# The recency factor of two more heads on GpSimd, and group work at other steps of the row pipeline

## The diff under test

GpSimd takes the factor for heads 0, 1, 4, 5, 6 and 7, and the matmul of line 1327 stays for heads 2 and 3 alone. `near` moves ahead of `max_parts` within a step. Splitting a piece of expert weights, on GpSimd in four of every eight rows, moves from step 5 to step 7. The backward scan moves from step 3 to step 5 on VectorE, and other work done once in a group moves by a step or two. One set of routing matmuls is cut in two.

```diff
-BY_POOL = 2
+BY_POOL = (0, 1, 4, 5, 6, 7)
...
 # GpSimd
                 for h in range(NH):
+                    if i.exists and h in BY_POOL:
+                        near(i, h)
                     if h == 0 and nxt.exists:
                         max_parts(nxt)
-                    if i.exists and h % HG < BY_POOL:
-                        near(i, h)
                     if h == 1 and done.exists:
                         deviation(done)
-                    if h == 1 and begins_group(ahead) and ahead.group > 0:
+                    if h == 2 and begins_group(ahead) and ahead.group > 0:
                         deviation_of_inputs(ahead.group)
...
-                    if h == 5 and begins_group(scan) and scan.group > 0:
+                    if h == 6 and begins_group(scan) and scan.group > 0:
                         both_averages(scan.group)
-                    if h == 5 and i.exists and 1 <= i.u <= 4:
+                    if h == 7 and i.exists and 1 <= i.u <= 4:
                         split_piece(i.first // L, i.u - 1)
...
 # ScalarE
-                    if h == 2 and begins_group(here) and here.group > 0:
+                    if h == 1 and begins_group(here) and here.group > 0:
                         normed_high(here.group)
...
-                    if h == 6 and begins_group(ahead) and ahead.group > 0:
-                        rstd_wide(ahead.group)
...
+                    if h == 5 and begins_group(ahead) and ahead.group > 0:
+                        rstd_wide(ahead.group)
...
 # VectorE
-                    if h == 0 and begins_group(here) and here.group > 0:
-                        normed_inputs(here.group)
...
-                    if h == 3 and scans:
-                        average_backward(scan.group)
                     if h == 4 and old.exists:
                         o_normed(old)
+                    if h == 5 and scans:
+                        average_backward(scan.group)
                     if h == 6 and done.exists:
                         norm2_low(done)
+                    if h == 7 and begins:
+                        normed_inputs(ahead.group)
...
 # TensorE
-                if h % HG < BY_POOL:
+                if h in BY_POOL:
                     last.then_inc(s_st, 1)
                     return
...
-                pe.wait_ge(s_near, row.count(2 * BY_POOL, BY_POOL * (g + 1)))
+                pe.wait_ge(s_near, row.count(len(BY_POOL), sum(h < HG * (g + 1) for h in BY_POOL)))
...
-                    if h == 7 and begins:
-                        turn_rstd(ahead.group, nxt if nxt.exists else None)
                     if h == 6 and old.exists:
                         project(old)
+                    if h == 6 and begins:
+                        turn_rstd(ahead.group, nxt if nxt.exists else None)
```

More of the change, by code:

```diff
@@ L961, in iteration @@
             def iteration(i):
-                scan, ahead, here, new, mid, nxt, old, done, past = (i.plus(k) for k in (7, 6, 5, 3, 2, 1, -1, -2, -3))
+                scan, ahead, new, mid, nxt, old, done, past = (i.plus(k) for k in (7, 6, 3, 2, 1, -1, -2, -3))
                 scans = begins_group(scan) and scan.group > 0
@@ L1015, in iteration @@
                         choice_columns(0)
-                    if at == (ROUTE + 6, 6):
+                    if at == (ROUTE + 6, 7):
                         choice_biases(0)
@@ L1455, in iteration @@
                     if at == (ROUTE + 6, 4):
-                        choose_biases(0)
+                        choose_biases(0, 0)
+                    if at == (ROUTE + 6, 6):
+                        choose_biases(0, 1)
                     if at == (B - 1, 3):
@@ L1500, in spread_choices, with choose_biases @@
                 last.then_inc(s_r, 1)
-            def choose_biases(m):
+            def choose_biases(m, part):
                 n = BATCHES[m][1]
@@ L1505, in choose_biases @@
                 pe.wait_ge(s_bias, 32)
-                for c in range(HC):
+                for c in range(HC // 2 * part, HC // 2 * (part + 1)):
                     pe.matmul(route_bank(m)[:, AT_A + c * TOPK * n:AT_A + (c + 1) * TOPK * n], b1f[:, c * D:(c + 1) * D],
                               onehot_t[:, 0:TOPK * n], start=True, stop=True)
-                pe.matmul(route_bank(m)[:, AT_C:AT_C + TOPK * n], b2f[:], onehot_t[:, 0:TOPK * n],
-                          start=True, stop=True).then_inc(s_r, 1)
+                if part == 1:
+                    pe.matmul(route_bank(m)[:, AT_C:AT_C + TOPK * n], b2f[:], onehot_t[:, 0:TOPK * n],
+                              start=True, stop=True).then_inc(s_r, 1)
             e = []
@@ L1576, in route @@
                 if b == 29:
-                    choose_biases(1)
+                    choose_biases(1, 0)
+                    choose_biases(1, 1)
             def tail(n):
```

## What the kernel has to compute

```
h = tok(x)                                   # 64 sequences of 250 tokens, 128 features
attn = q @ k / sqrt(16)                      # 8 heads
bias = where(pos <= 0, pos * log(0.9), 0)    # recency: pos = key - query
h = h + softmax(attn + bias) @ v @ w_out + b_out
h = h + ffn(layernorm(h))                    # 8 experts, the 2 best of each sequence
...
# tok: differences along time, W_ve, averages forward and backward (two scans), W_lin
```

## The kernel as it stood

| What | us |
| --- | --- |
| median of 3 runs (lowest, highest) | 1004.23 (1003.86, 1006.35) |
| profiled execution: its time, its span | 1005.7, 1003.9 |
| busy in the stretch 200 to 340 us (140 us): TensorE matmul, VectorE, ScalarE, GpSimd | 137.00, 120.11, 113.94, 98.91 |
| busy in the stretch 620 to 1004 us (384 us): the same | 373.87, 314.41, 271.57, 52.74 |

### One profiled run, no edit

One profiled execution on the slowest core, in us unless ns is written; L12 is line 12 of the kernel. 1 busy time (PEld: TensorE's weight loads), 2 busy tenths in 40 slices (PEclk: granted clock), 3 DMA queues, 4 the chain that ended last, 5 costly groups with the idle time before them and its releaser, 6 DMA issues.

```text
span 1003.9 us, 28223 instructions
## 1 busy us (share of the span) xinstructions
PE 957.1 (95%) x9216; PEld 773.7 (77%) x9216; DVE 833.1 (83%) x1758; ACT 742.6 (74%) x1838; POOL 458.6 (46%) x838
## 2 busy tenths in 40 slices
PE   3799999999999999999999999899999999999997
PEld 2577777777777777777777766688888888888886
DVE  5788888888888888888888885588888888888886
ACT  2378887887887878887887776777767777777775
POOL 4257667676677676676686554319400000000000
PEclk9999999999999999999999998999999999999999
DMA  2322322322322323323323220111111111111111
GB/s 54 94 62 77 92 72 73 97 70 76 91 74 74 93 70 82 89 78 84 83 70 87 72 54 23 38 43 53 45 50 44 52 43 49 47 51 45 52 45 41
DMA packets 115002, 64.95 MB, mean 65 GB/s; under 512 B 74637, under 2 KB 113813, under 8 KB 114865
## 3 DMA queue, kind: packets, MB, share of 16 engines
q1 hardware_dynamic: 114145, 62.94, 23.2%
q10 hardware_dynamic: 720, 0.20, 0.1%
HBM read 15.36 MB, written 16.38 MB: 32 GB/s over the span
## 4 chain that ended last, share of the span: by engine, by line
PE 83%; DVE 9%; ACT 2%; issue 2%; SPq 2%; DMA 2%; ACTq 0%; DVEq 0%
PE ps_o L1344 11%; PE ps_st L1319 11%; PE ps_s L1292 10%; PE ps_st L1533 8%; PE ps_qk L1549 8%; PE ps_s L1533 8%; PE ps_in L1549 8%; DVE mx L921 4%; PE ps_tail L1378 3%; PE ps_st L1327 2%; PE ps_tail L1244 2%; PE ps_tail L1560 2%; PE ps_tail L1357 2%; PE ps_qk L1257 1%; PE ps_qk L1244 1%
## 5 line engine op out<-in xcount | busy, mean ns | idle before, releaser
L921 DVE TENSOR_REDUCE mx<-ps_s 125x2 f32<-125x500 f32 x512 | 338.5, 671 | 77.9 <-PE ps_s L1292 71.2
L705 ACT ACTIVATE pt<-ps_st 125x500 f32<-125x500 f32 x512 | 304.6, 596 | 94.5 <-PE ps_st L1327 86.4
L1319 PE MATMUL ps_st<-stacks 100*125 100x250 bf16 x1024 | 205.0, 282 | 1.0 <-ACT pt L705 0.9
L1292 PE MATMUL ps_s<-stacks 96*125 96x250 bf16 x1024 | 200.0, 277 | 5.7 <-DVE mx L921 4.6
L600 POOL TENSOR_TENSOR pt<-pt,factor 125x250 f32<-125x250 f32 x256 | 172.5, 689 | 30.2 <-ACT pt L705 29.9
L1138 DVE TENSOR_TENSOR stacks<-stacks 128x1000 bf16<-128x1000 f32 x128 | 154.0, 1203 | 4.4
L1319 PEld LDWEIGHTS ps_st<-stacks 100*125 100x125 bf16 x1024 | 115.9, 138 | 32.5 <-ACT pt L705 21.3
L1292 PEld LDWEIGHTS ps_s<-stacks 96*125 96x125 bf16 x1024 | 124.9, 140 | 17.9 <-issue 7.4
L1344 PE MATMUL ps_o<-pt,v_sb 125*17 125x250 f32 x2048 | 134.8, 381 | 0.0
L775 ACT ACTIVATE stacks<-ps_st,b_sel 128x250 f32<-128x250 f32 x256 | 99.1, 471 | 38.5 <-PE ps_st L1533 38.5
L1136 DVE CAST stacks<-stacks 128x1000 bf16<-128x1000 f32 x128 | 86.9, 679 | 43.3 <-PE ps_qk L1549 25.0
(11 more groups left out here) (211 smaller groups left out, 1604.1 us busy)
## 6 DMA issues: line engine op xcount, KB each, us to landing
stacks<-parts SPq DMA_DIRECT2D x384, 62.5 KB, 2.5
h_rows<-h_all SPq DMA_DIRECT2D x64, 125.0 KB
stacks<-h_rows SPq DMA_DIRECT2D x64, 125.0 KB
out_h<-stacks SPq DMA_DIRECT2D x64, 125.0 KB
wf<-in_w SPq DMA_DIRECT2D x16, 256.0 KB, 3.7
xq_rows<-xq SPq DMA_DIRECT2D x48, 62.5 KB
xe_rows<-xe SPq DMA_DIRECT2D x48, 62.5 KB, 2.5
x_raw<-in_x SPq DMA_DIRECT2D x16, 125.0 KB, 3.1
```

The lines of the kernel that those rows point to most:

```text
L705: act.activation(pt[0:P, h, :, :].rearrange("p a t -> p (a t)"), ps_st[h % 2][0:P, 0:NT * T], ACT.Exp, scale=LAMBDA).then_inc(s_exp, 1)
L921: dve.tensor_reduce(mx[0:P, row.u % 2, h * NT:(h + 1) * NT], ps_s[h % 2][0:P, 0:NT * T].rearrange("p (a t) -> p a t", a=NT), AX_X, ALU.max ...
L1292: last = pe.matmul(ps_s[h % 2][0:P, t * T:(t + 1) * T], head(0, row, h, ROWS_MAX, t * P, P), head(1, row, h, ROWS_MAX, 0, T), start=True, ...
L1319: last = pe.matmul(ps_st[h % 2][0:P, t * T:(t + 1) * T], head(1, row, h, ROWS_ALL, t * P, P), head(0, row, h, ROWS_ALL, 0, T), start=(t == ...
```

## Expected

The prediction took TensorE to bound the row stage: 1004.2 us, less about 18 us of savings, plus about 21 us of stalls, gave about 1007 us, range 987 to 1018.

## On the chip

About level: a run takes 0.39% more time than it did.

The changed kernel takes 1007.7 us (median of 15 runs, 1005.6 to 1011.41) and the kernel before, run beside it, 1003.86 us (1001.31 to 1006.35). The ratio is 1.0039, 95% interval 1.0029 to 1.0049: 0.4% slower. The profiled execution of the changed kernel has a span of 1007.1 us.

What follows compares the result with a forecast made beforehand.

Steps and rivals of the forecast that it cites:

- saved matmuls: TensorE, row stage: dropping the third matmul for heads 6 and 7 saves 128 matmuls, about 13.5 us.
- TensorE sets the pace of the row stage: Row stage: TensorE's matmuls make up nearly the whole chain, two score matmuls of 250 columns taking 0.21 us.
- GpSimd has room for 128 more products: GpSimd's queue, row stage: 128 more products of 0.67 us fit, but their order matters.
- The late maxima: Row's end, four of eight rows: TensorE's transpose stalls 0.6 to 0.9 us; 0.65 us in 32 rows, about 21 us.
- the forecast 0.2 us: Rows without the split of expert weights: each should run 0.2 us or more faster.
- The moves of group work: Backward scan on VectorE no longer ahead of the division TensorE awaits: 5 us saved of 5.8 us in 12 waits.

## Looking back

### Why the prediction was right on the total and wrong on its terms

**The time.** The forecast was 1007 us, slightly slower; the measurement is 1007.7 us against 1003.86. The change consists of two parts of opposite sign: with GpSimd at four heads and all moves of other work kept, the kernel took 989.2 us; with six heads, 1007.7 us. The number is right because two errors cancel, which is luck: the moves brought 14.4 us where 5 were forecast, and the two heads cost 18.5 us net where the forecast had 7.5 (21 us of stall less 13.5 us of saved matmuls). The two parts don't simply add: without the moves, six heads took 1005.0 us, 1.5 us more than the kernel before. **The main cause of the loss is that GpSimd can't carry the factor of six heads in the rows that also split expert weights.** That, with one late input that is told below, costs the 18.5 us net of the matmuls that it saves, and eats the 14.4 us that the moves bring.

**What bounds the kernel.** The prediction said that TensorE sets the pace of the row stage. That holds with four heads on GpSimd. In the changed kernel it doesn't hold in the rows with a split: between 283.9 and 309.5 us GpSimd waits for another engine only 0.46 us in all (in total, times, longest):

```profile
POOL pt L601 <- ACT pt L706: 0.5, 2, 0.3
```

These are gaps of 0.27 and 0.19 us ahead of two products; the rest is work and steps of under 0.1 us between dependent operations. Its row periods there, by the second operation on the maxima, are 9.39 us (286.78 to 296.17) and 9.65 us (296.17 to 305.82, without any such wait), while with four heads these two rows take 8.85 and 8.64 us. The step that failed is "GpSimd has room for 128 more products". The one figure on record ahead of it is an average of the stage (98.91 us busy of 140), and the rows are unequal: four of eight hold the split (1.37 us with its gap), and of these one holds 2.4 us of group work as well and another 1.6 us. The prediction did charge the split, but only for its place. Whether the six heads would fit if the splits were spread over the other rows was not run.

**The late maxima.** The mechanism was forecast in detail: product of head 7, split, product of head 0, then the maxima, TensorE's transpose delayed by 0.6 to 0.9 us, 21 us over 32 rows. It happened in three of the four rows with a split: 24 waits of 0.5 us, 12.2 us in all. But it is only where the overload surfaces. With the split back at its old step the kernel took 1005.8 us, and the second weighing waited (8.9 us) instead; with the maxima ahead of the product it took 1009.4 us, and ScalarE waited 25.0 us, instead of 8.6, for the deviation that its normalization reads; with six heads and no move at all, 1005.0 us. Order moves the wait about, and doesn't remove it. What removes it is less work: with the same order and the same six heads, but 0.9 us less of split a row, the row stage's mean fell from 9.208 to 8.995 us a row, about 13.6 us if carried over to 64 rows, and with one head fewer on GpSimd the kernel took 992.0 us.

**The rest of the 18.5 us.** In the two rows of eight that make the smoothed inputs (u = 1 and 5; u is the row's number modulo 8, and splits come in u = 1 to 4), GpSimd takes these up only after the product of head 6, and TensorE's next product of the group waits for them. From the start of TensorE's step before it to the start of that product it is 0.21 us with four heads, 0.56 with five and 0.66 with six. These rows take 9.67 us instead of 9.31 with five or six heads, split or no split: 0.36 us in 16 rows, 5.8 us. The row u = 0, without a split, scatters between 8.54 and 9.49 us in the changed kernel (8.97 on average, 8.72 with four heads), at times with a wait for a DMA; that wasn't followed up.

**The saved matmuls.** Priced at 0.105 us each, 13.5 us for 128. In the two rows of eight without split, scan or loss (u = 6 and 7) the row got 0.12 and 0.10 us shorter against four heads, for two matmuls: about half of the price. The starts of TensorE's matmuls in these rows show why: the two that are gone had taken 0.22 us, as priced, but the score matmuls for the maxima now take 0.06 and 0.09 us more per row, and one more product 0.03. Not all rows without the split ran the forecast 0.2 us faster than before the change: u = 5 and 7 did (9.67 for 9.87, 8.54 for 9.11), u = 0 and 6 became slower (8.97 for 8.63, 8.73 for 8.69).

**The moves of group work.** Priced at 5 us, for the scan that no longer stands ahead of the division; worth 14.4 us. This term was mis-sized by almost three times. The row times give two places of equal weight (four heads with all moves against the kernel before): rows with the scan, u = 1 and 5, fall by 0.55 and 0.56 us, and rows with the inputs' high and low parts, u = 3 and 7, by 0.64 and 0.47 us; each pair makes 8.9 us if carried over to 64 rows, and the others give back 2.6 us. The second place was in the trace of before, 60 to 620 us:

```profile
PE ps_o L1402 <- ACT o_sb L718: 4.1, 15, 0.3
```

TensorE's router matmul waited 4.1 us in 15 waits for ScalarE's copy of the attention output, which came late behind the cast of a group's inputs; the change puts that cast a step earlier. The prediction left this out, and for the scan it took the listed wait (5.8 us in 12 waits) as an upper bound, where the rows gained more. That each of these two moves accounts for its pair of rows is read from the place; no run undid them one by one.

**Rivals.** That the products and VectorE slow each other can't be the cause. VectorE's reductions take 670 ns before and 671 ns after, the products 690 and 685 ns (means, 60 to 600 us). The Trainium skill, in "SBUF — State Buffer", section "Who interferes with whom", says that a reduction on VectorE never contends with GpSimd for their shared ports on this chip; the two means of the reductions agree with that. With VectorE's scans it is otherwise: fourteen products of the changed kernel took 0.92 to 1.12 us, and each of them began while a scan ran, as here:

```profile
309.72 0.73 DVE L820 TENSOR_TENSOR_SCAN x_left<-keep,starts,x_diff 128x249 f32<-128x249 f32 x1
...
309.80 1.12 POOL L601 TENSOR_TENSOR pt<-pt,factor 125x250 f32<-125x250 f32 x1 [0.27 <-ACT pt L706]
```

That makes 4.9 us of GpSimd's time, all in rows u = 4 and 5. The kernel before lost 6.0 us in this way, in products and splits, and rows u = 2 and 3, which lose most, hold no such product. That load alone decides is refuted too: with the factor of heads 0 to 5 on GpSimd, as many products, the kernel took 1118.4 us, because the product of head 3 came behind group work and the first weighing waited for it (48 waits, 83.4 us in all). Load sets the loss of this change; a product that misses its due time can cost much more.

### What to carry to other kernels

An engine's room must be counted for the fullest row or group, in the order in which the work comes, not from its busy share over the stage: here GpSimd was 71% busy on average before the change (98.91 of 140 us) and 82% after it (442.2 of 540 us, 60 to 600 us), and yet it was full for nearly three rows running (0.46 us of waiting in 25.6). When putting work in another order only moves a wait to another consumer, suspect that the engine is full, and take work away as a test. And a change of several parts is worth taking apart even when its total is known: here one part alone, without the other, was 1.5% faster than the kernel before.

### What was not expected of the hardware

After a long wait TensorE didn't come back at its full pace. In the kernel with heads 0 to 5 on GpSimd (stretch and its length; busy us and instructions of TensorE's matmuls, its weight loads, VectorE, ScalarE and GpSimd; the granted clock of TensorE; DMA's share and GB/s):

```profile
298.00:302.00 4.00, 3.19 (x31) 2.62 (x27) 3.97 (x13) 3.98 (x11) 3.59 (x9) 1.00 0.28 72
302.00:304.40 2.40, 0.00 (x0) 0.00 (x0) 0.57 (x1) 0.09 (x1) 2.32 (x5) 1.00 0.38 100
304.40:307.40 3.00, 2.95 (x24) 2.07 (x25) 0.00 (x0) 1.10 (x3) 1.21 (x2) 0.60 0.18 49
...
310.00:314.00 4.00, 4.00 (x44) 2.81 (x43) 3.58 (x11) 3.50 (x10) 3.00 (x8) 1.00 0.18 48
```

TensorE had been idle for 3.26 us; the next 3 us ran at a mean granted clock of 0.60, a mixture of its levels of 1.2 and 2.4 GHz, and a pair of score matmuls took 0.63 us there against 0.38 at 300.60. From 310 us on the clock is back at 1.00. So a long stall costs its own length and some of the work behind it. In the changed kernel, where TensorE's longest wait is 1.1 us, the clock stays at 1.00 from 60 to 600 us.
